# Cross-attention: probabilities exponentiated from transposed scores instead of transposed on TensorE

## What was changed

Scores are made twice. `scores` makes them by rows of queries for the maxima and row sums; its three split products are stacked along the contraction, so that one matmul of 96 rows replaces three of 32. `transposed_scores` makes them by rows of keys, from the same stacked tiles and a 97th row that holds the negated maximum of each query (a row of ones on the other side), and ScalarE exponentiates these straight into transposed, not yet normalised probabilities. The inverse row sums go through DRAM to all partitions, and VectorE multiplies the product of `attend` with them (`scale_out`); GpSimd adds x1 (`add_out`), into which the bias of v is now folded. All four maxima of a batch are taken and rounded together (`round_shift`) before the first exponential. Slot s now projects batch s, makes the scores of b = s - 1, and attends c = s - 2. The last batch keeps the old way, with transposes. The core of the diff:

```diff
+            def stack_kq(a):
+                p = a.of2()
                 sp.wait_ge(kl_saved, count(a, 1, 1))
+                sp.wait_ge(ql_saved, count(a, 1, 1))
+                for r in range(REP):
+                    sp.dma_start(kq_dram[p][:, :, r, :], kq_parts[p][r * D:(r + 1) * D].bitcast(F32)).then_inc(kq_written[p], 16)
+                sp.wait_ge(kq_written[p], a.uses2() * (16 * REP))
+                for group, pair in enumerate((slice(KH, QH + 1), slice(KL, QH + 1, 2), slice(KH, QL + 1, 2))):
+                    sp.dma_start(kq_st[p][group * D:(group + 1) * D].bitcast(F32),
+                                 kq_dram[p][:, pair].rearrange("d t r n -> d t (r n)")).then_inc(kq_stacked[p], 16)
+            def stack_shift(b):
+                p = b.of2()
+                sp.wait_ge(shift_done, count(b, 1, 1))
+                sp.dma_start(shift_dram[p].rearrange("(j q) -> q j", j=NT), shift[:].bitcast(F32),
+                             allow_slow_non_contiguous=True).then_inc(shift_written[p], 16)
+                sp.wait_ge(shift_written[p], b.uses2() * 16)
+                sp.dma_start(kq_st[p][STACK:STACK + 1, Q, :].bitcast(F32), shift_dram[p].unsqueeze(0)).then_inc(shift_stacked[p], 16)
...
             def exponential(b, j):
-                act.wait_ge(negmax_done, count(b, NT, j + 1))
+                act.wait_ge(shift_done, count(b, 1, 1))
+                nc.scalar.activation(probs[:, j, :], s_ps[j][:], ACT.Exp, bias=shift[:, j:j + 1].bitcast(F32),
+                                     accum_out=rowsum[:, j:j + 1]).then_inc(exp_done, 1)
+            def transposed_exponential(b, i):
+                act.wait_ge(st_ready, count(b, NT, i + 1))
+                nc.scalar.activation(pt[:, i, :], s_ps[i][:], ACT.Exp).then_inc(expt_done, 1)
+            def save_pt_high(b, i):
+                act.wait_ge(expt_done, count(b, NT, i + 1))
+                nc.scalar.copy(pt_h[:, i, :], pt[:, i, :]).then_inc(pth_saved, 1)
...
@@ ScalarE, steady slot @@
+                    transposed_exponential(c, 0)
+                    save_pt_high(c, 0)
+                    transposed_exponential(c, 1)
+                    save_v_high(s, 2)
+                    save_pt_high(c, 1)
+                    transposed_exponential(c, 2)
+                    save_v_high(s, 3)
+                    save_pt_high(c, 2)
+                    transposed_exponential(c, 3)
+                    save_pt_high(c, 3)
+                    save_theta_high(s)
+                    save_mt(s)
+                        exponential(b, 0)
+                        exponential(b, 1)
+                        save_v_high(s.plus(1), 0)
+                        save_t1_high(s)
+                        exponential(b, 2)
+                        exponential(b, 3)
+                        save_v_high(s.plus(1), 1)
+                        save_k_high(s)
+                        save_q_high(s)
...
+            def row_max(b, rows):
+                for j in rows:
+                    dve.wait_ge(s_ready, count(b, NT, j + 1))
+                    nc.vector.tensor_reduce(negmax[:, j:j + 1], s_ps[j][:], AX_X, ALU.max, negate=True).then_inc(max_steps, 1)
+            def round_shift(b):
+                dve.wait_ge(max_steps, count(b, NT, NT))
+                nc.vector.tensor_copy(shift[:], negmax[:]).then_inc(shift_done, 1)
...
@@ VectorE, steady slot @@
+                    save_pt_low(c, 0)
+                    save_pgv(s, 2)
+                    save_pt_low(c, 1)
+                    save_pgv(s, 3)
+                    save_pt_low(c, 2)
+                    save_pt_low(c, 3)
+                    save_theta_low(s)
+                        row_max(b, range(NT))
+                        round_shift(b)
+                        save_pgv(s.plus(1), 0)
+                        save_t1_low(s)
+                        for h in range(CK):
+                            save_x1(s, h)
+                        scale_out(c, 0)
+                        row_inverse(b)
+                        save_pgv(s.plus(1), 1)
+                        save_k_low(s)
+                        save_q_low(s)
+                        split_x_high(s.plus(1))
+                        if at_most(s, B - 3):
+                            split_high(s.plus(2))
+                        scale_out(c, 1)
...
             def product_wy(a, c):
                 if c == 0:
+                    pe.wait_ge(thetal_saved, count(a, 1, 1))
                     pe.wait_ge(t1h_saved, count(a, 1, 1))
+                    if not is_static(a, LAST):
+                        pe.wait_ge(pgv_saved, count(a.plus(1), NT, 1))
+                else:
+                    pe.wait_ge(t1l_saved, count(a, 1, 1))
...
             def scores(b):
+                p = b.of2()
+                pe.wait_ge(kq_stacked[p], b.uses2() * (16 * 3))
+                for j in range(NT):
+                    nc.tensor.matmul(s_ps[j][:], kq_st[p][0:STACK, Q, j * P:(j + 1) * P], kq_st[p][0:STACK, K, :],
+                                     start=True, stop=True).then_inc(s_ready, 1)
+            def transposed_scores(b):
+                p = b.of2()
+                pe.wait_ge(shift_stacked[p], b.uses2() * 16)
+                for i in range(NT):
+                    pe.wait_ge(exp_done, count(b, NT, i + 1))
+                    nc.tensor.matmul(s_ps[i][:], kq_st[p][0:STACK + 1, K, i * P:(i + 1) * P], kq_st[p][0:STACK + 1, Q, :],
+                                     start=True, stop=True).then_inc(st_ready, 1)
...
@@ TensorE, steady slot @@
+                    transposed_scores(c)
+                    project_pgv(s, 2)
+                    project_pgv(s, 3)
+                    attend(c, 0, range(0, 6))
+                    project_theta(s)
+                    product_mt(s)
+                    attend(c, 0, range(6, 9))
+                    scores(b)
+                        project_pgv(s.plus(1), 0)
+                        product_t1(s)
+                        attend(c, 0, range(9, 12))
+                        product_wy(s, 0)
+                        product_wy(s, 1)
+                        project_pgv(s.plus(1), 1)
+                        project_k(s)
+                        project_q(s)
+                        attend(c, 1, range(0, 12))
```

More of the change, by code:

```diff
@@ L111, in xattn_kernel @@
         bn = sb("bn", [P, 8, CK])
[L112 removed]
+        x1_bias = sb("x1_bias", [P, CK])
+        q_bias = sb("q_bias", [P, 1])
         warm = sb("warm", [P, N], mybir.dt.bfloat16)
         exp_warm = sb("exp_warm", [P, CK])
+        ones = sb("ones", [P, N])
         x_sb = [sb(f"x_sb{p}", [P, CK, N]) for p in range(2)]
[L117 removed]
+        ctx_sb = [sb(f"ctx_sb{p}", [P, CK, N]) for p in range(4)]
         ctx_h = [sb(f"ctx_h{p}", [P, CK, N], F32R) for p in range(2)]
@@ L178, in xattn_kernel @@
+        last_max_done, last_inv_done, last_probs_done = sem("last_max_done"), sem("last_inv_done"), sem("last_probs_done")
+        last_pt_ready, last_out_saved = sem("last_pt_ready"), sem("last_out_saved")
         block = stack.enter_context(nc.Block())
[L180 to L204, removed]
+        LAST = B - 1
+        def run_slots(eng, slot, end):
+            slot(Batch(0, 0))
+            slot(Batch(0, 1))
+            with eng.Fori(1, B // 4) as quad:
+                for off in range(-2, 2):
+                    slot(Batch(quad, off))
+            slot(Batch(0, B - 2))
+            slot(Batch(0, B - 1))
+            end()
@@ L207, in _, with at_least, at_most @@
+        def at_least(batch, n):
+            return batch.number() >= n if isinstance(batch.quad, int) else True
+        def at_most(batch, n):
+            return batch.number() <= n if isinstance(batch.quad, int) else True
         @block.sync
@@ L254, in _, with slot @@
-            run_slots(sp, slot)
+                sp.dma_start(out_rows[b.number(), c], out_sb[b.of2()][:, c, :]).then_inc(out_free[b.of2()], 16)
+            def slot(s):
+                if at_most(s, B - 3):
+                    n = s.plus(2)
+                    sp.dma_start(ctx_sb[n.of4()][:], ctx_rows[n.number()]).then_inc(ctx_loaded[n.of4()], 16)
+                if at_most(s, B - 2):
+                    n = s.plus(1)
+                    if at_least(s, 1):
+                        sp.wait_ge(x1_saved, count(s.plus(-1), CK, CK))
+                    sp.dma_start(x_sb[n.of2()][:], x_rows[n.number()]).then_inc(x_loaded[n.of2()], 16)
+                if is_static(s, B - 1):
+                    spread_last_k()
+                if at_least(s, 1):
+                    stack_shift(s.plus(-1))
+                    spread_inverse(s.plus(-1))
+                if at_least(s, 2):
+                    store(s.plus(-2), 0)
+                if at_most(s, B - 2):
+                    stack_kq(s)
+                if at_least(s, 2):
+                    store(s.plus(-2), 1)
@@ L255, in _, with end @@
+            def end():
+                for c in range(CK):
+                    store(Batch(0, LAST - 1), c)
+                for c in range(CK):
```

(282 more changed lines are left out.)

565 lines of the change are left out of this document (220 added, 345 removed).

## The program it belongs to

```python
# first layer
g_x     = conv1x1(g_w, g_b, ctx).T          # rows are positions
theta_x = conv1x1(theta_w, theta_b, x).T
phi_x   = conv1x1(phi_w, phi_b, ctx)
W  = theta_x @ phi_x / 512
y  = (W @ g_x).T
wy = batch_norm(conv1x1(w_w, w_b, y))
x1 = wy + x
# second layer
q = x1.T @ Wq.T + bq                        # 512 x D
k = Wk @ ctx + bk                           # D x 512
v = Wv @ ctx + bv                           # 256 x 512
attn = softmax(q @ k, axis=-1)              # 512 x 512
out  = v @ attn.T + x1
```

## Where the time went without the edit

| what | before |
|---|---|
| time, median of 3 runs | 337.35 us (335.99 to 337.41) |
| the profiled execution's own time | 335.69 us |
| span of the profiled execution | 333.9 us |
| granted TensorE clock | 1.0 of full speed (2.4 GHz) |
| DMA moved | 36.85 MB |
| 180 to 200.4 us | TensorE busy 20.40 of 20.40 us, VectorE 15.25, ScalarE 9.41, GpSimd 4.80 |

### Profiler output for the unedited kernel

How to read it: one execution, slowest core, us unless ns; L and a number is a source line. 1 busy time by engine, 2 the same in 40 slices (tenths; PEclk the granted TensorE clock), 3 DMA queues, 4 the chain that set the end, 5 groups by cost and what they waited for, 6 DMA issues and landing times.

```text
span 333.9 us, 6051 instructions
## 1 busy us (share of the span) xinstructions
PE 324.6 (97%) x2102; PEld 246.0 (74%) x2103; DVE 240.3 (72%) x499; ACT 154.6 (46%) x372; POOL 75.7 (23%) x36
## 2 busy tenths in 40 slices
PE   7987999999999999999999999999999999999996
PEld 2655878787786878778787777878778687877754
DVE  5766777686867767686786777768677777867773
ACT  4246355281634618163461726346273543717350
POOL 1250221303222140322205022220502223041000
PEclk9999999999999999999999999999999999999999
DMA  7226044160613416052341605234160432512011
GB/s 273 105 86 199 0 127 143 49 219 32 199 43 117 151 63 204 2 183 82 110 157 47 220 0 172 95 110 157 47 219 1 143 124 95 172 47 94 2 63 63
DMA packets 25546, 36.85 MB, mean 110 GB/s; under 512 B 2496, under 2 KB 12864, under 8 KB 25536
## 3 DMA queue, kind: packets, MB, share of 16 engines
q1 hardware_dynamic: 25392, 36.71, 32.6%
q10 hardware_dynamic: 144, 0.01, 0.0%
HBM read 26.22 MB, written 10.49 MB: 110 GB/s over the span
## 4 chain that ended last, share of the span: by engine, by line
PE 92%; DVE 4%; ACT 2%; DMA 1%; issue 0%; DVEq 0%
PE ring_ps L636 39%; PE pv_ps L765 29%; PE s_ps L735 8%; PE s_ps L727 4%; PE ring_ps L685 4%; PE s_ps L651 3%; PE ring_ps L694 2%; PE s_ps L713 2%; DMA ctx_sb<-ctx_dram 1%; ACT probs L313 1%; DVE ctx_l L449 1%; PE ring_ps L792 1%; DVE phig L483 0%; DVE v_l L484 0%; DVE wtheta_h L458 0%
## 5 line engine op out<-in xcount | busy, mean ns | idle before, releaser
L264 POOL TENSOR_TENSOR ctx_l<-ctx_sb,ctx_h 128x1024 fp32r<-128x1024 f32 x15 | 35.9, 2394 | 165.4 <-DVE ctx_h L399 165.4
L313 ACT ACTIVATE probs<-s_ps,negmax 128x512 f32<-128x512 f32 x64 | 44.2, 697 | 43.6 <-DVE negmax L468 43.6
L765 PE MATMUL pv_ps<-pt_l,v_h 128*128 128x512 f32 x128 | 56.4, 440 | 0.0
L765 PE MATMUL pv_ps<-pt_h,v_h 128*128 128x512 f32 x128 | 52.3, 408 | 0.4 <-ACT pt_h L324 0.4
L270 POOL TENSOR_TENSOR x_l<-x_sb,x_h 128x1024 fp32r<-128x1024 f32 x16 | 38.4, 2398 | 55.3 <-DVE x_h L405 55.3
L765 PE MATMUL pv_ps<-pt_h,v_l 128*128 128x512 f32 x128 | 50.7, 396 | 0.0
L468 DVE TENSOR_REDUCE negmax<-s_ps 128x1 f32<-128x512 f32 x64 | 39.7, 683 | 9.7 <-PE s_ps L727 9.7
L636 PE MATMUL ring_ps<-pgv_wh,ctx_h 128*128 128x512 f32 x128 | 43.5, 421 | 1.5 <-DVE v_l L484 0.6
L483 DVE TENSOR_TENSOR phig<-ring_ps,pack_a 128x256 f32<-128x256 f32 x64 | 27.1, 424 | 20.4 <-ACT v_h L308 19.7
L636 PE MATMUL ring_ps<-pgv_wl,ctx_h 128*128 128x512 f32 x128 | 40.3, 396 | 0.1
L636 PE MATMUL ring_ps<-pgv_wh,ctx_l 128*128 128x512 f32 x128 | 40.1, 395 | 0.0
(11 more groups left out here) (80 smaller groups left out, 469.5 us busy)
## 6 DMA issues: line engine op xcount, KB each, us to landing
ctx_sb<-ctx_dram SPq DMA_DIRECT2D x16, 512.0 KB, 3.7
x_sb<-x_dram SPq DMA_DIRECT2D x16, 512.0 KB, 4.5
k_all<-k_dram SPq DMA_DIRECT2D x64, 128.0 KB, 2.7
out_dram<-out_sb SPq DMA_DIRECT2D x32, 256.0 KB, 2.1
k_dram<-k_parts SPq DMA_DIRECT2D x16, 128.0 KB, 1.9
pgv_raw<-w_pgv_dram SPq DMA_DIRECT2D x1, 512.0 KB, 4.8
pack_b<-w_pack_b_dram SPq DMA_DIRECT2D x1, 288.0 KB, 6.3
pack_a<-w_pack_a_dram SPq DMA_DIRECT2D x1, 224.0 KB, 5.2
```

The source lines that it names most:

```text
L264: nc.gpsimd.tensor_tensor(ctx_l[b.parity][:], ctx_sb[b.parity][:], ctx_h[b.parity][:].bitcast(F32), ALU.subtract).then_inc(ctx_l_done, 1)
L313: nc.scalar.activation(probs[:, j, :], s_ps[j][:], ACT.Exp, bias=negmax[:, j:j + 1], accum_out=rowsum[:, j:j + 1]).then_inc(exp_done, 1)
L765: last = nc.tensor.matmul(pv_ps[c][:], v[p][:, i, c * P:(c + 1) * P], pt[:, i, :], start=(step == 0), stop=(step == 3 * NT - 1))
```

## On the chip

The edit cost 54.3% of the run time.

The changed kernel took 520.23 us, median of 4 runs (517.75 to 521.17), against 336.71 us for the kernel before, measured beside it: a ratio of 1.543 (95% interval 1.537 to 1.548). It is slower by over half, where the forecast was 364 us.

The account below looks back on a forecast made before the run. The prediction took a chain of other engines under TensorE to bound each steady slot, at 21.7 us instead of 19.7. Over 13 slots that adds 26 us, filling and draining about 2, giving 364 us, range 350 to 374.

Parts of the forecast that it names:

- TensorE set the time before: Whole kernel before the change: TensorE busy for 97% of the span, a steady slot about 19.7 us of gapless work.
- a slot without waits: Steady slot by TensorE work alone: 1.75 and 0.9 us removed, 1.87 us added, falling to about 18.9 us.
- It idles some 2.8 us in every steady slot: Steady slot: TensorE has about 3.4 us of work during a 6.2 us chain, so the slot becomes about 21.7 us.
- a chain of about 6.2 us: From the start of the scores to wy: maxima, exponentials, copy of v, VectorE's save and handoffs, some 6.2 us.
- the slower outcome: Whole kernel: slower by over 0.5%, chance 0.89.
- the sum: Whole kernel: 13 steady slots 2.0 us longer each, 26 us more, and about 2 us for filling and draining.
- The rival named: Steady slot: the engines' chain hides, slot near 18.9 us, kernel about 328 us; faster by over 0.5% got 0.08.
- Filling and draining: Both ends of the kernel: a pipeline one batch deeper, with an old-style last batch, costs about 2 us more.

## Afterwards

### Why the prediction was right in direction and wrong in size

The main cause: every batch writes two vectors of 2 KB to DRAM, scattered as 512 elements of 4 bytes, and each write takes 7.9 to 8.9 us to land. SyncE's program issues and awaits them one behind the other, ahead of the transfers that stack the next batch's keys and queries, and the next scores wait for those. So a slot is a closed loop of 31.3 us, 16.8 us of it these two writes by their medians. With both written in runs of 16 bytes, bytes, waits and order of issue kept, they landed in 1.4 us, the slot fell to 21.4 us, and the kernel took 374.05 us instead of 520.23. That kernel leaves out the order of the positions and writes a constant for the shifts; with the same constant written in scattered elements it took 527.78 us (one run).

- TensorE set the time before, and the change takes work from it: right. The prediction put a slot without waits at 18.9 us against 19.7. With the writes in runs and ScalarE's copies of v and t1 put ahead of its first two exponentials, slots ran at 19.3 us, with waits of TensorE still in them.
- "It idles some 2.8 us in every steady slot, and the slot becomes about 21.7 us": right as far as it goes, but not what ruled. The prediction said that TensorE would wait behind four maxima, two exponentials, the copy of v and VectorE's save, a chain of about 6.2 us. With the writes in runs of 16 bytes the chain measured 5.7 us and the slot 21.4 us. Putting the copies of v and t1 ahead of the two exponentials then took 30 us off (374 to 344 us), which shows that this chain was the next limit. So the slower outcome was forecast for a cause that is real but is the smaller part of it: with the writes in runs the measured 374.05 us lies at the upper edge of the range of 350 to 374, and the 146 us above it come from what the prediction left out.
- The step that failed: the sum held only terms of the engines. The change's transfers (the shifts to a row, the inverse to all partitions, the stacking) got no price, and it was taken without a word that they hide beside the engines. The stacking was like the way of the keys through DRAM before, but the two small writes were like no transfer before: element by element 2 KB took 7.9 to 8.9 us, where the kernel before wrote 128 KB of keys in 1.9 us. And SyncE's program, in which shift, inverse and stacking stand in a row, was not followed through. In place of hidden transfers the runs showed transfers as 64% of the chain of waits, the two writes alone as 47%, and a slot of 31.3 us instead of 21.7.
- The rival named, that the chain of the engines hides and the kernel ends at 328 us, was not it; the strongest rival, a longer chain through another program, was not named.
- Filling and draining, put at 2 us more than before, was sized too small. The kernel with both writes in runs of 16 bytes has a span of 370.7 us from its first to its last instruction; 14 slots of 21.4 are 299.7, so 71 us lie outside them, where the same reckoning of before gives 333.9 - 14 x 19.7 = 58 us. The difference is 13 us.

The lower clock of TensorE, 0.861 in the mean, is a consequence more than a cause: in the slot that was read TensorE ran 4.3 us at 0.50 of full speed (1.2 GHz) after 7 us of idling, the mean came back to 0.977 with the writes in runs and to 0.999 with ScalarE's new order on top, and TensorE was only 11% of the chain that ended last.

Of the 184 us that the change costs, the layout of the two writes accounts for 146 (520 to 374), and ScalarE's order, changed after it, for 30 (374 to 344). The 8 that stay over the kernel before fit the longer fill and drain less the shorter slots; that is argued and was not tried by itself.

### What to carry to other kernels

Price every new transfer by its separate pieces, how many and how short, and not by its bytes alone, and take none as hidden until it is found where it stands in the program of the engine that issues it and what waits behind it there. Moving the wait was not enough where the next transfer was in the same queue: with the writes scattered and only the wait for the inverse moved behind the stacking, the kernel still took 496.64 us. And when two delays stand in a row, what mending one brings is bounded by what it had been hiding: with the shifts alone in runs of 16 bytes the kernel took 472.92 us (one run), 3.1 us a slot less where 6.5 had been counted.

### What the runs showed of the hardware that was not expected

A write of 2 KB took 1.4 us as 128 runs of 16 bytes and 7.9 to 8.9 us as 512 elements of 4 bytes: four times the pieces, about six times the time. A write of 64 KB that was issued behind such a scattered write landed in 10.2 us, where it took 3.0 us when SyncE waited for the scattered write first.

VectorE's low part of the transposed probabilities (`pt_l`) now has both inputs in SBUF, and GpSimd works more (123.2 us of the span instead of 75.7). The instruction took 0.68 us as the median, but 1.71 us in the slot that was read, and 2.77 us at the longest. VectorE and GpSimd of the kernel after:

```profile
247.56 1.71 DVE L701 TENSOR_TENSOR pt_l<-pt,pt_h 128x512 fp32r<-128x512 f32 x1
```

```profile
245.87 2.86 POOL L333 TENSOR_TENSOR ctx_l<-ctx_sb,ctx_h 128x1024 fp32r<-128x1024 f32 x1
```

GpSimd's instruction ends at 248.73, and VectorE's 0.54 us later, at 249.27: that is most of its usual 0.68 us. The Trainium skill, page "SBUF — State Buffer", section "Who interferes with whom", says that a VectorE instruction with two SBUF inputs contends with a GpSimd instruction that reads SBUF. The trace agrees with that, though no run here took GpSimd's work away. It cost little: TensorE waited 6.8 us in all for this tile.
